# Batch 0 ahead of batch 1 from the first norm to the feed-forward block, and the next turn's q and k at the end of each turn

### Which function is being tuned?

```python
h = tok(x)                                      # 16-head attention over 512 tokens, width 256, softmax
h = concatenate([cls_tok, h], axis=1)           # 513 tokens
h = h + lru(layernorm(h))                       # the first stage after attention
h = h + conv_ffn(layernorm(h))                  # the first feed-forward block
h = h + selective_scan(layernorm(h))
h = h + gated_ffn(layernorm(h))                 # its end is the end of a turn
# where
def lru(x):
    xn = (x - mu) * rsqrt(var + 1e-5) * w + b   # a norm of its own
    alpha = sigmoid(xn @ W_alpha.T + b_alpha)
    u = xn @ W_B.T + b_B
    h_all = scan: h_t = alpha_t * h_{t-1} + u_t
    return h_all @ W_C.T + b_C + D * x
def conv_ffn(x):                                # bit_linear(a, w) = act_quant(a) @ weight_quant(w).T
    return bit_linear(silu(depthwise_conv1d(bit_linear(x, w1))), w2)
def act_quant(x):                               # one scale per token
    scale = 127 / clip(max(abs(x), axis=-1), 1e-5)
    return clip(round(x * scale), -128, 127) / scale
def gated_ffn(x):
    return bit_linear(silu(bit_linear(x, w_gate)) * bit_linear(x, w_up), w_down)
```

### Which lines change?

Two things are changed.

From the first norm to the feed-forward block, the two batches no longer go side by side. The mean, square, variance and inverse roots of batch 0's first norm are made in steps of attention in which batch 1's heads are still being worked on; the alpha products of batch 0 take the place of the fillers before the last head group's output projection. After attention the lists of PE, ACT and DVE alternate between the batches, batch 0 a few operations ahead. Batch 1's second variance, its token maxima and its quantiser's rows stand among the feed-forward block's products. Most fillers of this stretch are taken out, and two more loads of ScalarE's tables for each turn come in.

At the end of each turn but the last, PE makes q and k of the next turn's batch 0 in two of the slots, in place of fillers, ACT and DVE split them between the tiles of the last quantiser, and SyncE stacks the first head group's parts before the turn's output is stored. The other groups are stacked at the start of the turn. In front of the first turn the same is done among the setup of the quantised weights. In the last turn a small product stands for each pair.

```diff
-WARM = {"affine": 20, "T0": 12, "I1_0": 10, "T1_1": 14, "I1_1": 6, "LN3": 8, "T2": 4, "T3_1": 14, "I3_1": 6}
-WARM_O = 4
+WARM = {"I1_0": 10, "T1_1": 14, "I1_1": 6, "LN3": 8, "T2": 4}
...
+LRU_ORDER = [("a0", 0), ("a1", 0), ("mean0", 1), ("u0", 0), ("u1", 0), ("var0", 1), ("c0", 0), ("c1", 0), ("a0", 1),
+             ("a1", 1), ("u0", 1), ("mean2", 0), ("u1", 1), ("var2", 0), ("c0", 1), ("c1", 1), ("T0", 0), ("I0", 0),
+             ("S0", 0), ("mean2", 1)]
+
+AMONG = {1: (("var2", 1),), 4: (("T0", 1),), 5: (("I0", 1), ("S0", 1))}
+
+AT_R2, AT_N2, AT_T0, AT_I0 = 2, 3, 5, 6
...
-    order.extend((n, 0) for n in QK_ORDER)
     for a, b in (QK_ORDER[:2], QK_ORDER[2:]):
         order.extend((None, None, (a, 1), (b, 1)))
     for p in range(PAIR):
         order.extend((None, None, ("v0", p), ("v1", p)))
-    ln(0)
-    each("a0", "a1", "u0", "u1")
-    each("c0", "c1")
-    ln(2)
-    quantiser(0)
+    order.extend((None, None))
+    order.extend(LRU_ORDER)
     for s in range(PAIR * HT + CONV_LAG):
+        order.extend(AMONG.get(s, ()))
...
-    quantiser_end = [("T3", 1), ("I3", 1), ("S3", 1)]
-    order.extend(quantiser_end)
-    each("y0", "y1")
+
+    order.extend([("n0", 0), ("T3", 1), ("n1", 0), ("I3", 1), None, ("S3", 1), None, ("y0", 0), None, ("y1", 0), None, None,
+                  ("y0", 1), None, ("y1", 1)])
...
+MEAN_STEP, SQUARE_STEP, VAR_STEP, RSTD_STEP, NORM_STEP, AFFINE_STEP = (O_STEP + n for n in (2, 3, 4, 5, 6, 7))
...
+        if s == MEAN_STEP:
+            u.extend(("mean", n) for n in range(2))
+        if s == VAR_STEP:
+            u.extend(("var", n) for n in range(2))
...
+            def stack_part(j, part, stacked, of):
+
+                dst, slots = ((q_stack, Q_PARTS), (k_stack, K_PARTS))[of]
+                o = j % 2 * (P // 2)
+                for n, which in enumerate(slots):
+                    if which == part:
+                        sp.dma_start(dst(slice(HD * n, HD * n + HD), HG * j, HG),
+                                     parts[0][o:o + P // 2, part, QK_PLACE[2 * (j // 2) + of]]).then_inc(stacked, 16)
+
+            def stack_first(sems):
+
+                for part, made in enumerate((sems.high, sems.mid, sems.low)):
+                    for of in range(2):
+                        sp.wait_ge(made, of + 1)
+                        stack_part(0, part, sems.stacked, of)
+                sp.wait_ge(sems.stacked, 12 * 16)
+
+            stack_first(at_first)
+            sp.nop().then_inc(turn_start, 1)
...
+                def stack_rest(j):
+                    if j == NG // 2:
+
+                        sp.wait_ge(at_first.mid, 4)
+                        sp.wait_ge(at_first.low, 4)
+                    for part in range(3):
+                        for of in range(2):
+                            stack_part(j, part, stacked0[j], of)
+
+                for j in range(1, NG - 1):
+                    stack_rest(j)
                 for m in range(len(MAX_GROUPS)):
                     stack_max(m)
                     if m == 0:
-                        stack_heads(NG - 1)
+                        stack_rest(NG - 1)
                         store_parts()
...
-                    sp.wait_ge(q_ready, 4 * PAIR)
-                    sp.wait_ge(q_first, 2 * PAIR)
+
+                    sp.wait_ge(f_silu, HT * PAIR)
                     for p in range(PAIR):
                         load_x(i + 1, p)
+                    stack_first(ahead)
...
+            def products_ahead(sems, k):
+
+                name = QK_ORDER[k]
+                wt, c = (wq if name[0] == "q" else wk), int(name[1])
+                for n in range(KT):
+                    mm = nc.tensor.matmul(ahead_bank(k), wt[:, n, c * P:(c + 1) * P], xin[:, 0, n], start=(n == 0),
+                                          stop=(n == KT - 1))
+                if sems is ahead and k % 2:
+                    mm.then_inc(full[FILLS[f"n{k // 2}", 0][0]], 1)
+                else:
+                    mm.then_inc(sems.full, 1)
...
+                def halves(key, stream):
+
+                    for n, (a, b) in enumerate(HALVES):
+                        unit_ready((key, n))
+                        for k in range(KT):
+                            mm = nc.tensor.matmul(unit((key, n))[:, 0:b - a], mean_w[:, :], stream[:, k, a:b],
+                                                  start=(k == 0), stop=(k == KT - 1))
+                        mm.then_inc(unit_full, 1)
...
+                    if s == MEAN_STEP:
+                        pe.wait_ge(cls_ready, 1)
+                        pe.wait_ge(unit_free, UNITS["O", 0, 1] + 1)
+                        halves("mean", hres[:, 0])
+                    if s == VAR_STEP:
+                        pe.wait_ge(squared0[0], 1)
+                        halves("var", mid2(0, 1))
...
-                        keep_busy(psum[:, spare * BANK:(spare + 1) * BANK], WARM_O)
+
+                        pe.wait_ge(probs_ready, 2 * HG * NGRP)
+                        pe.wait_ge(affine, KT)
+                        recurrence_inputs("a", wa, 0)
...
-                layer_norm(0, lambda p: hres[:, p])
-                warm("a0", 0, WARM["affine"])
-                for p in range(PAIR):
-                    pe.wait_ge(affine, 2 * p + 2)
-                    for name, wt in (("a", wa), ("u", wB)):
-                        for c in range(KT):
-                            fill(f"{name}{c}", p, [(wt[:, k, c * P:(c + 1) * P], mid2(p, 1)[:, k]) for k in range(KT)])
-                for p in range(PAIR):
-                    pe.wait_ge(l0_scanned, p + 1)
-                    for c in range(KT):
-                        fill(f"c{c}", p, [(wC[:, k, c * P:(c + 1) * P], mid2(p, 5)[:, k]) for k in range(KT)])
-                layer_norm(2, lambda p: hres[:, p])
-                token_maxima(0)
-                token_rows(0)
+                pe.wait_ge(cls_ready, PAIR)
+                mean(0, 1)
+                recurrence_inputs("u", wB, 0)
+                variance(0, 1)
+                recurrence_outputs(0)
+                pe.wait_ge(affine, 2 * KT)
+                recurrence_inputs("a", wa, 1)
+                recurrence_input("u0", wB, 1)
+                pe.wait_ge(h1_ready, KT)
+                mean(2, 0)
+                recurrence_input("u1", wB, 1)
+                variance(2, 0)
+                recurrence_outputs(1)
+                token_maxima(0, (0,))
+                token_rows(0, (0,))
+                pe.wait_ge(h1_ready, 2 * KT)
+                mean(2, 1)
                 for s in range(PAIR * HT + CONV_LAG):
+                    for part, b in AMONG.get(s, ()):
+                        if part[0] == "v":
+                            variance(2, b)
+                        elif part[0] == "T":
+                            token_maxima(0, (b,))
+                        elif part[0] == "I":
+                            token_rows(0, (b,))
...
+                def next_heads(c):
+                    slot_free(f"n{c}", 0)
+                    if last:
+
+                        nc.tensor.matmul(flat_slot(f"n{c}", 0), w1[:, 0, 0:P], w1[:, 0, 0:BANK], start=True,
+                                         stop=True).then_inc(full[NEXT[c]], 1)
+                        return
+                    if c == 0:
+                        pe.wait_ge(x_in[0], i * 16 + 32)
+                    for k in (2 * c, 2 * c + 1):
+                        products_ahead(ahead, k)
+
+                next_heads(0)
                 token_maxima(3, (1,))
+                next_heads(1)
                 token_rows(3, (1,))
...
+            def high_ahead(sems, k):
+                name = QK_ORDER[k]
+                wait_ahead(act, sems, k)
+                run(parts[0][:, 0, QK_PLACE[k]], ahead_bank(k), ACT.Identity,
+                    bias=col("b" + name[0], int(name[1]))).then_inc(sems.high, 1)
+
+            def mid_ahead(sems, k):
+                act.wait_ge(sems.rest, k + 1)
+                run(parts[0][:, 1, QK_PLACE[k]], rest0[k], ACT.Copy).then_inc(sems.mid, 1)
...
+                    if s == SQUARE_STEP:
+                        act.wait_ge(unit_free, UNITS["mean", 1] + 1)
+                        run(mid2(0, 1), mid2(0, 0), ACT.Square).then_inc(squared0[0], 1)
+                    if s == RSTD_STEP:
+                        both_roots_first()
+                    if s == AFFINE_STEP:
+                        affine_part(0)
                 invert_sums(NGRP - 1)
 
-                layer_norm(0)
                 nc.scalar.preload_act_table(ACT.Sigmoid)
-                for p in range(PAIR):
-                    act.wait_ge(ln_normed, q_of(0, p))
-                    for c in range(KT):
-                        run(mid2(p, 1)[:, c], mid2(p, 1)[:, c], ACT.Identity, bias=col("lnb", c),
-                                      scale=col("lnw", c)).then_inc(affine, 1)
                 act.wait_ge(pads, 4)
-                for p in range(PAIR):
-                    for c in range(KT):
```

(204 more changed lines are left out.)

296 lines of the change are left out of this document (141 added, 155 removed).

### Where does the old version spend its time?

The page is one execution under the profiler, slowest core; times in us unless marked ns, Lnnn a source line. Parts: engine busy times, 40 slices in busy tenths (PEclk is TensorE's granted clock), DMA queues, the critical chain, the costliest instruction groups (busy, mean ns, idle before and its releaser), DMA issues.

```text
span 2542.4 us, 26885 instructions
## 1 busy us (share of the span) xinstructions
PE 2142.9 (84%) x9366; PEld 1193.9 (47%) x9366; DVE 2029.6 (80%) x2434; ACT 1488.5 (59%) x2363; POOL 1120.8 (44%) x562
## 2 busy tenths in 40 slices
PE   3998878897799887989779898788978988878897
PEld 1326664345423765434542476543553246644445
DVE  6865879997785588998788477999788747799977
ACT  2654468765275447875537544787453644577744
POOL 1220249982222115997222111799522311279952
PEclk8999999999899998999899998899989999889998
DMA  6200000000220000000031000000003100000000
GB/s 202 84 6 1 1 1 1 1 1 1 83 77 1 1 1 0 1 1 1 1 109 51 1 1 1 1 0 1 1 13 112 36 1 1 1 1 0 1 1 17
DMA packets 41087, 51.45 MB, mean 20 GB/s; under 512 B 9072, under 2 KB 32368, under 8 KB 40944
## 3 DMA queue, kind: packets, MB, share of 16 engines
q1 hardware_dynamic: 40944, 49.62, 6.3%
HBM read 26.25 MB, written 10.49 MB: 14 GB/s over the span
## 4 chain that ended last, share of the span: by engine, by line
DVE 40%; PE 39%; ACT 9%; issue 8%; POOL 3%; DMA 1%; SPq 1%; DVEq 0%; ACTq 0%; POOLq 0%
DVE big L1983 16%; PE psum L755 11%; PE psum L902 5%; ACT big L1197 4%; PE psum L818 3%; ACT mid L1197 3%; PE psum L890 3%; PE psum L875 3%; PE psum L1057 3%; DVE big L1652 2%; PE psum L1089 2%; POOL big L2132 2%; DVE mid L1596 2%; DVE negmax L1704 2%; DVE mid L1524 2%
## 5 line engine op out<-in xcount | busy, mean ns | idle before, releaser
L1197 ACT ACTIVATE big<-psum 128x512 f32<-128x512 f32 (+2 forms) x604 | 455.8, 774 | 277.3 <-PE psum L890 146.8
L2132 POOL TENSOR_TENSOR big<-big 128x2048 f32<-128x2048 f32 x124 | 561.8, 4530 | 41.3 <-DVE big L1983 41.2
L1057 PE MATMUL psum<-big,ident 128*128 128x512 f32 x992 | 507.0, 617 | 65.6 <-POOL big L2132 65.6
L1983 DVE TENSOR_TENSOR_SCAN big<-psum,b,big 128x512 f32<-128x512 f32 x404 | 490.2, 1265 | 6.9 <-ACT psum L1197 6.6
L1704 DVE TENSOR_REDUCE negmax<-psum 128x1 f32<-128x512 f32 x512 | 318.7, 678 | 47.2 <-PE psum L875 46.1
L1197 ACT ACTIVATE psum<-mid,aneg 128x512 f32<-128x512 f32 x404 | 268.5, 680 | 80.2 <-DVE big L1983 80.1
L1057 PEld LDWEIGHTS psum<-big,ident 128*128 128x128 f32 x992 | 174.4, 193 | 230.9 <-POOL big L2132 141.3
L875 PE MATMUL psum<-mid 96*128 96x512 bf16 x512 | 189.0, 389 | 49.3 <-DMA mid<-mid 38.1
L890 PE MATMUL psum<-mid 98*128 98x512 bf16 x512 | 182.2, 382 | 20.1 <-ACT big L1197 14.3
L1197 ACT ACTIVATE mid<-mid 128x513 f32<-128x513 f32 (+3 forms) x120 | 104.3, 883 | 154.7 <-DVE mid L1993 80.6
L2096 POOL TENSOR_TENSOR big<-big,mid 128x513 f32<-128x513 f32 x40 | 50.8, 1282 | 286.3 <-ACT big L1197 286.3
(11 more groups left out here) (224 smaller groups left out, 3837.5 us busy)
## 6 DMA issues: line engine op xcount, KB each, us to landing
mid<-mid SPq DMA_DIRECT2D x192, 64.0 KB, 2.6
mid<-scratch SPq DMA_DIRECT2D x192, 64.0 KB, 2.2
scratch<-big SPq DMA_DIRECT2D x4, 1536.0 KB, 6.1
out<-hres SPq DMA_DIRECT2D x8, 513.0 KB, 5.0
big<-in_x SPq DMA_DIRECT2D x8, 512.0 KB, 5.5
big<-in_w SPq DMA_DIRECT2D x2, 1024.0 KB, 6.4
big<-in_wg SPq DMA_DIRECT2D x1, 1024.0 KB, 9.7
big<-in_wu SPq DMA_DIRECT2D x1, 1024.0 KB, 11.6
```

Source lines behind the costliest of these rows:

```text
L1057: mm = nc.tensor.matmul(y_psum[:, c], ident[:, :], st(1, k)[:, c], start=(n == 0), stop=(n == NS - 1))
L1197: return nc.scalar.activation(o, a, func, **kw)
L1983: V.tensor_tensor_scan(st(0, k)[:, c], decays(DT * k + c), bx, b0[:, p, n, c:c + 1], ALU.mult, ALU.add).then_inc(scanned, 1)
L2132: G.tensor_tensor(st(1, k), st(0, k), c_row(k).unsqueeze(1).broadcast_to([P, DT, S]), ALU.mult).then_inc(hc_ready, 1)
```

### What were the times without the change?

| | |
|---|---|
| Time, median of 3 runs | 2540.73 us (2538.59 to 2546.09) |
| Time of the profiled execution | 2544.26 us |
| Its span | 2542.4 us |
| Mean granted TensorE clock | 0.946 |
| PE busy | 2142.9 us (84%) |
| DVE busy | 2029.6 us (80%) |
| ACT busy | 1488.5 us (59%) |
| POOL busy | 1120.8 us (44%) |
| Chain that ended last | DVE 40%, PE 39%, ACT 9%, issue 8%, POOL 3%, DMA 1% |

### What did the forecast say?

The prediction took the kernel, where the change acts, as bound by chains, not by a busy engine. Terms of -31, -6 and -52 us summed to -89 us, or 2452 us; queue losses made it 2460 us, range 2435 to 2500.

### What happened to the run time?

The edit hardly moved the run time (-0.43%).

The changed kernel takes 2530.55 us (median of 6 runs, 2525.37 to 2533.78) against 2540.72 us for the kernel before (6 runs): a ratio of 0.9957, 95% interval 0.9941 to 0.9973. It is faster by about 10 us, where about 80 us had been forecast, and lies outside the range of 2435 to 2500 us.

The account below looks back on a forecast made before the run.

Parts of the forecast that it names:

- the turns' boundaries: Last residual add to the next turn's first scores: q and k made in the quantiser's tail, net -10.5 us, three times, -31 us.
- running batch 0 ahead of batch 1: First norm to feed-forward block: batch 0's chain runs ahead of batch 1's, net -13 us, four times, -52 us.
- the price of batch 1's second norm and quantiser among the feed-forward tiles: Feed-forward block, DVE busy 58.87 of 67 us: taking in batch 1's second norm and quantiser costs +5 us a turn.
- the allowance for the queues: In-order queues with two batches in them lose some: 2460 us forecast in place of the summed 2452 us.
- Gap between attention and the first product: Attention's end to first feed-forward product: 59.3 us falls to 37 with waits, -22 us a turn.
- Attention's end: End of attention, PE busy 44.87 of 48.7 us: taking in batch 0's norm costs +4 us a turn.
- Hand-over between turns: Last residual add to the next turn's first scores: about 13.5 of the 14.5 us go.
- The turn's tail: Last quantiser's tail, DVE busy 21.44 of 23 us: eight passes of up to 0.74 us enter, 3 us on the path.
- Start: Start of the first turn: gains some 6 us.
- The strongest way to slower: Attention's end to feed-forward: queues waste the whole 22 us, gap's clock falls from 0.97 to 0.85, about 2568 us.
- Slower as a whole: Whole kernel slower than the one before: chance 0.05, against 0.92 for faster.

### Why was the prediction wrong?

Forecast: 2460 us, from -31 us at the turns' boundaries, -6 us at the start and -52 us for running batch 0 ahead of batch 1 from the first norm to the feed-forward block; this makes 2452 us, and 8 us in all were allowed for what in-order queues with two batches in them lose. Measured: 2530.55 us against 2540.72 us, -10 us. The first half of the change held its forecast and the second did not: with q and k of the next turn made ahead and the batches side by side as before, the kernel took 2507.52 us, 38 us less than the kernel before beside it (37 forecast).

**The step that failed** is the price of batch 1's second norm and quantiser among the feed-forward tiles. It was put at +5 us a turn, by the added work on DVE, the busiest engine there, and the allowance for the queues was 2 us a turn. The added work was sized rightly: DVE's busy time from the first feed-forward product to the first half maximum (a stretch called the ten tiles here) rose from 13.95 to 18.87 us. But the stretch went from 18.05 us in every turn to 40.06 to 43.98 us, +24 us a turn and +97 us in all. That took back all that the earlier first product had won (-96 us). The main cause of the small gain is this: the steps of batch 1's chain (roots and a table load on ACT, norm and maximum on DVE, maxima and rows on PE) stand between tiles in each engine's list, and each waits for another engine whose own list has tiles or steps in front. PE's idle time in the stretch rose from 1.4 to 14.9 us in every turn, of which one wait for DVE's maximum is 7.26 us and one for a PSUM slot that ACT empties late is 3.55 us. An estimate of the 24 us, from rows of the third turn: waits 13.5 us, PE's moved passes 5.5 us (variance 2.00, rows 2.75, maxima 0.71 as for batch 0 at a clock of 1.00), and the rest of PE's busy time, 3 to 7 us by turn, is the granted clock, which was 1.00 in the stretch before and 0.77 to 0.87 now. A chain isn't priced by the busy time that it adds.

This is shown by changing where the chain stands. With all of it ahead of the first product, the ten tiles take 18.7 to 19.1 us and the kernel 2506.19 us. With its steps two tiles later, the ten tiles take 32.0 to 32.6 us and the kernel 2494.10 us; in the third turn the work on each engine was the same and the clock no higher (0.84 against 0.87), and PE's idle time fell from 14.9 to 6.75 us. With the interleaving undone and q and k ahead kept, the kernel takes 2507.52 us, so the interleaving as made costs 23 us, and with the steps two tiles later it gains 13 us, where 52 had been forecast. The kernel with the later steps also had two empty places in the PSUM order; two such places alone, one tile earlier, leave the changed kernel at 2530.40 us. The Trainium skill ("PSUM — Partial Sum Buffer", section "Engine vs sequencer instructions") says that the queues of ScalarE, VectorE and GpSimd are strict FIFO and that matmuls start and complete in program order; the traces agree, as in the third turn the fifth product, which needed nothing of batch 1 and whose slot was free from 1476.25, started at 1484.88, behind batch 1's token maxima and their 7.26 us of waiting.

**The other steps:**

- Gap between attention and the first product, forecast -22 us: measured -22.6 to -25.8 us a turn, to 35.91 us each time (37 forecast). Right.
- Attention's end, forecast +4 us for batch 0's first norm: the attention stage grew by 3.8 to 6.6 us, +20.9 us in all. Right in mechanism, a little low in size: PE was near full there, and its busy time went up with the length (129.07 to 134.84 us over the third turn's attention, of 140.91 and 146.41 us).
- Hand-over between turns, forecast -13.5 us: measured -10.4, -10.9 and -12.7 us, 1 to 3 us short. After a turn of the loop some 4 us remain between the last residual add and the first scores, and only ahead of the last turn's copy of the body is it 1.22 us; what fills the 4 us stays open.
- The turn's tail, forecast +3 us: from the first half maximum to the last residual add the three turns with q and k ahead grew by 4.8, 3.9 and 2.6 us. About right; not measured apart from the rest of that stretch.
- Start, forecast -6 us: measured -10.8 us. The first scores had stood behind the whole setup of the quantised weights and the split behind it, and q and k now go in between.
- The strongest way to slower was that the queues waste the whole 22 us and that the clock falls besides. The first half is what happened: what the gap won, the ten tiles took. The second half missed its place: in the gap the clock did not fall (1.00 in all four turns), but it fell where nothing had been put for it, to 0.77 to 0.87 within the ten tiles. Slower as a whole had 5 chances in 100, and did not come.

With the price of that stretch as measured (+24 instead of +5 us), the forecast's own sum would be -89 + 4 x 19 = -13 us. The other terms missed by up to 8 us each (attention's end +5, the gap -8, hand-over +7, start -5), and that these nearly cancel is luck.

### What carries over to other kernels?

Price work that is moved into another chain's stream by what each of its steps waits for at its new place in each engine's list, not by its busy time: write down when each step's input is ready, and put the step where that time has passed. When two chains are interleaved and the stage they meet in is filled to 92% (PE 16.65 of 18.05 us), the steps have to stand late enough or ahead of it all; here ahead of it all was 24 us better than the place first chosen, and two tiles later was 36 us better. And measure the two halves of a change apart: here one brought 38 us and the other cost 23 us, and their sum looked like a small gain.

### What did the runs show of the hardware?

Taking out the fillers between attention and the feed-forward block cost no clock where real products took their place: the granted clock was 0.92 to 0.97 with them (PE busy 51.75 of 58.49 us in the third turn) and 1.00 in every turn without (30.84 of 35.91 us). That is no rule for fillers: in the kernel that had batch 1's norm and quantiser ahead of the first product, also without fillers, PE was busy 40.84 of 53.69 us there, and the clock was 0.89 to 0.93.

Where PE stood idle for 1 to 7 us at a time, among the tiles, the mean fell from 1.00 to 0.87 in the third turn and to 0.77 to 0.80 in the others. Three stretches of the changed kernel's third turn, one wait of PE and two groups of twelve passes of the same kind:

```profile
1476.50:1483.75 7.25, 0.00 (x0) 0.00 (x1) 3.58 (x4) 3.54 (x5) 2.26 (x2) 0.73 0.00 0
1495.61:1499.90 4.29, 4.29 (x13) 3.30 (x14) 0.00 (x0) 0.00 (x0) 0.00 (x0) 0.64 0.00 0
1500.85:1503.61 2.76, 2.76 (x14) 2.09 (x12) 2.76 (x3) 2.56 (x5) 1.26 (x1) 1.00 0.00 0
```

The clock fell where PE waited, and twelve passes took 4.29 us at 0.64 and 2.76 us at 1.00. With the waits gone (batch 1's steps ahead of the first product) it was 0.96 to 1.00 among the tiles, so the lower clock came with the waits and lengthened the stretch further. It did not make the difference in the third turn: with the steps two tiles later the mean was 0.84 and the stretch 7.6 us shorter.
